# VectorE's dependent pairs as separate stages, new orders for all engines, and attention logits in five PSUM banks

**Profiler page.** How to read it: one execution, slowest core, us unless ns; L and a number is a source line. 1 busy time by engine, 2 the same in 40 slices (tenths; PEclk the granted TensorE clock), 3 DMA queues, 4 the chain that set the end, 5 groups by cost and what they waited for, 6 DMA issues and landing times.

```text
span 264.9 us, 4447 instructions; the slowest of 8 cores (260.7 to 264.9 us)
## 1 busy us (share of the span) xinstructions
PE 256.9 (97%) x1422; PEld 217.6 (82%) x1422; DVE 182.7 (69%) x477; ACT 130.6 (49%) x271; POOL 189.8 (72%) x185
## 2 busy tenths in 40 slices
PE   6998999999999999999999999999999999999995
PEld 4787988889898888888888888888878989888973
DVE  3479998998989989875855768554386526544662
ACT  2387699788989835523364333532243341222220
POOL 7076579899999999999799799796586544621320
PEclk9999999999999999999999999999999999999999
DMA  5970255081823153654153561315234100011123
GB/s 127 260 258 0 31 192 160 12 226 32 229 66 145 20 191 92 180 155 158 41 139 94 191 207 40 104 34 111 50 114 110 63 0 0 2 40 40 40 83 119
DMA packets 15213, 27.52 MB, mean 104 GB/s; under 512 B 6665, under 2 KB 6921, under 8 KB 15190
## 3 DMA queue, kind: packets, MB, share of 16 engines
q1 hardware_dynamic: 14814, 27.22, 35.3%
q10 hardware_dynamic: 376, 0.01, 0.1%
HBM read 24.18 MB, written 3.05 MB: 103 GB/s over the span
## 4 chain that ended last, share of the span: by engine, by line
PE 84%; DMA 6%; DVE 3%; ACT 3%; POOL 1%; issue 1%; SPq 1%; ACTq 0%
PE gu L988 14%; PE gu L990 14%; PE gu L989 13%; PE tr L909 9%; PE down L1012 6%; PE down L1014 6%; PE down L1013 6%; PE att L963 6%; PE down L922 4%; DMA w_in<-w_by_chunks 3%; PE att L950 3%; DMA xn<-ctx_kv 2%; PE att L947 1%; DMA spread<-w_scales 1%; ACT sp L686 1%
## 5 line engine op out<-in xcount | busy, mean ns | idle before, releaser
L988 PE MATMUL gu<-wgu_hi,xT_hi 128*128 128x512 f32 (+1 forms) x192 | 73.2, 381 | 0.6 <-DVE h L871 0.6
L990 PE MATMUL gu<-wgu_hi,xT_lo 128*128 128x512 f32 (+1 forms) x192 | 71.6, 373 | 0.0
L989 PE MATMUL gu<-wgu_lo,xT_hi 128*128 128x512 f32 (+1 forms) x192 | 71.3, 371 | 0.0
L988 PEld LDWEIGHTS gu<-wgu_hi,xT_hi 128*128 128x128 f32 x192 | 36.3, 189 | 6.9 <-issue 1.0
L990 PEld LDWEIGHTS gu<-wgu_hi,xT_lo 128*128 128x128 f32 x192 | 36.1, 188 | 6.6
L989 PEld LDWEIGHTS gu<-wgu_lo,xT_hi 128*128 128x128 f32 x192 | 36.2, 188 | 6.1
L566 POOL TENSOR_TENSOR h<-codes,scales 128x512 f32<-128x512 f16 (+2 forms) x27 | 24.0, 887 | 22.8 <-DVE codes L771 22.7
L771 DVE TENSOR_SCALAR codes<-codes 128x544 uint16<-128x544 uint16 (+3 forms) x53 | 24.9, 474 | 19.8 <-ACT codes L632 19.5
L611 POOL TENSOR_TENSOR w_in<-codes,w_spread 128x1024 f32<-128x1024 f16 (+1 forms) x16 | 35.3, 2204 | 2.4 <-DVE codes L771 2.3
L566 POOL TENSOR_TENSOR h<-h,scales 128x512 f32<-128x512 f32 (+2 forms) x27 | 24.3, 902 | 16.3 <-DVE scales L764 16.2
L603 POOL TENSOR_TENSOR w_in<-w_in,w_spread 128x1024 f32<-128x1024 f32 (+1 forms) x16 | 30.5, 1906 | 6.4 <-DMA w_in<-w_by_chunks 4.5
(11 more groups left out here) (93 smaller groups left out, 489.8 us busy)
## 6 DMA issues: line engine op xcount, KB each, us to landing
w_in<-w_by_chunks SPq DMA_DIRECT2D x15, 512.0 KB, 5.5
w_rows<-w_by_rows SPq DMA_DIRECT2D x13, 512.0 KB, 4.5
w_spread<-spread SPq DMA_DIRECT2D x6, 512.0 KB, 6.5
x<-x SPq DMA_DIRECT2D x8, 256.0 KB, 8.0
w_spread<-spread SPq DMA_DIRECT2D x8, 256.0 KB, 5.1
out<-x SPq DMA_DIRECT2D x8, 256.0 KB, 2.0
spread<-w_scales SPq DMA_DIRECT2D x26, 32.0 KB
w_rows<-w_by_rows SPq DMA_DIRECT2D x3, 256.0 KB, 3.1
```

The lines of the kernel that those rows point to most:

```text
L988: pe.matmul(dst, xT_hi[:, t, k, :], hi, start=(k == 0), stop=False)
L989: pe.matmul(dst, xT_hi[:, t, k, :], lo, start=False, stop=False)
L990: last = pe.matmul(dst, xT_lo[:, t, k, :], hi, start=False, stop=(k == KD - 1))
```

**Old kernel.**

| what | value |
| --- | --- |
| measured time, median of 3 | 284.87 us (267.91 to 285.06) |
| span of the profiled execution, slowest core | 264.9 us |
| spans of the 8 cores | 260.7 to 264.9 us, granted clock 0.999 to 1.000 |
| PE busy | 256.9 us (97%) |
| POOL busy | 189.8 us (72%) |
| DVE busy | 182.7 us (69%) |
| ACT busy | 130.6 us (49%) |
| chain that ended last | PE 84%, DMA 6%, DVE 3%, ACT 3%, POOL 1% |

**Task.**

```
def fp4_quant_dequant(x):                 # blocks of 16 along the last dim
    scale = maximum(max(abs(xb)) / 6.0, 1e-12)
    xn = xb / scale
    q = _GRID[searchsorted(_MID, abs(xn))] * sign(xn) * scale

# attention: 8 heads of 64; K, V = the two halves of ctx; Q = layernorm(x)
logits  = einsum('bhqd,bhkd->bhqk', Q * 64**-0.5, K) + b + -1e30 * (1 - mask)
x = x + tanh(g_xattn) * (softmax(logits) @ V)

# feed-forward on layernorm(x), fp4_linear quantizes both operands
h = silu(fp4_linear(xn, w_gate)) * fp4_linear(xn, w_up)
x = x + tanh(g_ffn) * fp4_linear(h, w_down)
```

**Modification.**

- On DVE, pairs and triples of instructions that wait for each other become stages of their own, with other stages between them: LN into LN and LA, Y into YR, YM and YA, Z into Z and ZA, and the three kinds of block scales into the maxima (WS, XS, HS) and the rest (WI, XI, HI).
- The tables of all five engines are rewritten.
- The logits, and with them PV, of halves 0 to 9 rotate over five PSUM banks: two of `att` and the three of `gu`; halves 10 to 15 use the two of `att` as before. GU 0 to 2 wait for the last half in their bank.
- The transposes of K become a stage (KT), and their two copies move from ACT to DVE (KC). V comes in one load to a buffer of its own instead of two. K's load stands behind two loads of x in SP's table.
- The 36 `keep_warm` matmuls ahead of PE's table go; those in the table are 56 instead of 102.
- The maxima and sums of four halves are kept instead of two.

```diff
+SCALE_STEPS = 3
...
+WIDE, EARLY_BANKS = 10, 5
+SP_BUFS, SPT_BUFS, Q_BUFS, QT_BUFS = 2, 2, 1, 1
+
+
+def bank_of_half(n):
+
+    return n % EARLY_BANKS if n < WIDE else n % 2
+
+
+def last_half_in(gu_bank):
+
+    return max((m for m in range(WIDE) if bank_of_half(m) == 2 + (gu_bank - 1) % 3), default=None)
+
+
+def half_before(n):
+
+    return max((m for m in range(n) if bank_of_half(m) == bank_of_half(n)), default=None)
...
 VECTOR_STEPS = """
-LN0 B0 WS0 SM0 LN1 SM1 WS1 LN2 Y0 Y1 SM2 WQ0 Z0 LN3 SM3 LN4 Y2 XS0 SM4 WS2 Y3 WL0 Z1 WQ1 SM5 Y4 LN5 WL1
-SM6 WS3 Y5 XQ0 WL2 XS1 SM7 WQ2 WL3 Z2 Y6 XQ1 Y7 SM8 XL0 SM9 WS4 Z3 Y8 LN6 WQ3 SM10 Y9 XL1 XS2 SM11 Z4 XS3
...
+LN0 LA0 B0 LN1 LA1 KC0 KC1 LN2 SM0 LA2 LN3 SM1 WS0 LA3 WI0 SM2 SM3 WS1 YR0 WI1 YR1 YM0 YM1 WQ0 LN4 YA0 YA1 SM4 Z0 WS2
+LA4 WI2 LN5 YR2 ZA0 YR3 YM2 SM5 YA2 YM3 LA5 WQ1 LN6 SM6 XS0 YA3 LA6 XI0 WL0 SM7 SM8 WS3 Z1 WI3 YR4 ZA1 YR5 YM4 YM5
+YA4 WL1 WQ2 SM9 YR6 YA5 XS1 Z2 XQ0 YM6 YR7 ZA2 YA6 XI1 SM10 WL2 WL3 WS4 SM11 YM7 YR8 XQ1 WI4 YM8 XL0 YR9 YA7 YM9 WQ3
...
 TENSOR_STEPS = """
-QT0 W5 SC0 W1 SC1 W5 PT0 W4 PT1 W11 PV0 W1 QT1 PV1 W2 SC2 W2 SC3 W1 QT2 W1 PT2 W5 PV2 W9 SC4 PT3 WT0 W2
-PV3 W2 PT4 W7 SC5 PV4 QT3 WT1 W8 SC6 PT5 W1 WT2 PV5 W2 PT6 W9 SC7 W1 WT3 QT4 PV6 W8 PT7 XT0 W2 PV7 SC8 W4
-SC9 W4 PT8 W3 PT9 PV8 QT5 XT1 PV9 W2 SC10 GU0 SC11 PT10 GU1 PT11 PV10 QT6 PV11 XT2 GU2 SC12 GU3 XT3 SC13
...
+W23 KT0 QT0 W3 SC0 QT1 SC1 PT0 W1 SC2 SC3 PT1 W1 PV0 W2 PV1 PT2 QT2 W6 SC4 PT3 PV2 QT3 SC5 PV3 SC6 PT4 W3 QT4 SC7 WT0
+PV4 W3 PT5 SC8 PT6 W1 WT1 PV5 W7 PT7 PV6 SC9 QT5 PT8 PV7 WT2 SC10 WT3 PV8 SC11 W1 PT9 W3 PT10 XT0 PV9 PV10 PT11 W2
+QT6 PV11 XT1 GU0 GU1 SC12 SC13 GU2 XT2 PT12 GU3 PT13 PV12 XT3 GU4 GU5 QT7 PV13 HT0 SC14 GU6 SC15 XT4 GU7 PT14 HT1 GU8
+XT5 PV14 PT15 DN0 GU9 PV15 HT2 DN1 GU10 DN2 DN3 HT3 GU11 XT6 DN4 DN5 GU12 DN6 XT7 DN7 HT4 GU13 GU14 GU15 HT5 GU16 HT6
...
-    TURNS = [("K", 0)] + [stage for stage in steps(TENSOR_STEPS) if stage[0] in TURN_TAKEN]
+    TURNS = [stage for stage in steps(TENSOR_STEPS) if stage[0] in TURN_TAKEN]
...
-        negmax, rs = columns[:, 42:50], columns[:, 50:58]
+        negmax, rs = columns[:, 42:58], columns[:, 58:74]
...
+        def logits_bank(n):
+            k = bank_of_half(n)
+            return gu[(k - 1) % 3][:, 0, :] if k >= 2 else att[:, k, :]
...
-            load_x(0)
-            sync.dma_start(k_in, ctx_kv[:, 0:D]).then_inc(k_loaded, 16)
-            load_weights(0)
-
             for stage, n in steps(SYNC_STEPS):
-                if stage == "XD" and n > 0:
+                if stage == "KD":
+                    sync.dma_start(k_in, ctx_kv[:, 0:D]).then_inc(k_loaded, 16)
+                if stage == "XD":
                     load_x(n)
                 if stage == "V":
-
-                    sync.wait_ge(zeroed, 1)
-                    for j in (0, 1):
-                        sync.dma_start(of_values(v[:, j, :])[:, :, 0:DH],
-                                       ctx_kv[:, D + HALF_COLS * j:D + HALF_COLS * (j + 1)].rearrange(
-                                           "k (h d) -> k h d", d=DH)).then_inc(v_loaded, 16)
+                    sync.dma_start(v_in, ctx_kv[:, D:2 * D]).then_inc(v_loaded, 16)
...
-            act.wait_ge(zeroed, 2)
-            act.wait_ge(turn_filled, 1)
-            for half in (0, 1):
-                rows = slice(DH * half, DH * (half + 1))
-                src = turn_bank(0)[rows, 0:PAIRS * KEYS].rearrange("p (a k) -> p a k", k=KEYS)
-                act.activation(kT[rows, :, half, :], src, ACT.Copy, scale=DH ** -0.5).then_inc(kT_made, 1)
...
-            def block_scales(buf, sc, inv, done, first):
-
+            def block_tops(buf, sc, done):
                 n = buf.shape[1] // BLOCK
                 dve.tensor_reduce(gapped_top(sc, n), blocks(buf).rearrange("p (r c) k -> p r c k", c=TOP_ROW), AX.X,
                                   ALU.max, apply_absolute_value=True).then_inc(done, 1)
-                dve.wait_ge(done, first + 1)
+
+            def block_scales(n, sc, inv, done, first):
+
                 tops, m = gapped_top(sc, n + TOP_ROW), n + TOP_ROW
                 dve.tensor_scalar(run_of(inv, m, TOP_ROW), tops, ABOVE / GRID_MAX, TINY_SCALE, ALU.mult, ALU.max
                                   ).then_inc(done, 1)
                 dve.tensor_scalar(run_of(sc, m, TOP_ROW), tops, 1.0 / (CODE * GRID_MAX), TINY_SCALE / CODE, ALU.mult,
                                   ALU.max).then_inc(done, 1)
-                dve.wait_ge(done, first + 2)
+                dve.wait_ge(done, first + 1)
                 dve.reciprocal(inv[:, 0:n], inv[:, 0:n]).then_inc(done, 1)
...
+                elif stage == "KC":
+                    rows = slice(DH * n, DH * (n + 1))
+                    src = turn_bank(TURN["KT", 0])[rows, 0:PAIRS * KEYS].rearrange("p (a k) -> p a k", k=KEYS)
+                    dve.wait_ge(zeroed, 2)
+                    dve.wait_ge(turn_filled, TURN["KT", 0] + 1)
+                    dve.tensor_scalar(kT[rows, :, n, :], src, DH ** -0.5, None, ALU.mult).then_inc(kT_made, 1)
                 elif stage == "LN":
                     m = n % 2
                     dve.wait_ge(x_loaded[n], 16)
                     if n >= 2:
+                        dve.wait_ge(ln1_aggr, n - 1)
+                    dve.bn_stats(stat1[:, 6 * m:6 * m + 6], x1[:, n, :]).then_inc(ln1_stats, 1)
+                elif stage == "LA":
+                    m = n % 2
+                    dve.wait_ge(ln1_stats, n + 1)
+                    if n >= 2:
                         dve.wait_ge(q_made, n - 1)
-                    norm_statistics(x1[:, n, :], stat1[:, 6 * m:6 * m + 6], mv1[:, 2 * m:2 * m + 2],
-                                    ln1_step, 2 * n)
+                    dve.bn_aggr(mv1[:, 2 * m:2 * m + 2], stat1[:, 6 * m:6 * m + 6]).then_inc(ln1_aggr, 1)
                 elif stage == "SM":
-                    tops, logits = negmax[:, HALF * (n % 2):HALF * (n % 2 + 1)], of_keys(att[:, n % 2, 0:HALF_KEYS])
+                    tops, logits = negmax[:, HALF * (n % 4):HALF * (n % 4 + 1)], of_keys(logits_bank(n)[:, 0:HALF_KEYS])
                     dve.wait_ge(logits_ps, n + 1)
                     dve.tensor_reduce(tops, logits, AX.X, ALU.max, negate=True).then_inc(maxima_made, 1)
-                elif stage == "Y":
+                elif stage == "YR":
+                    m = n % 4
+                    dve.wait_ge(pv_ps, n + 1)
+                    if n >= 4:
+                        dve.wait_ge(att_scaled, n - 3)
+                    dve.reciprocal(rs[:, HALF * m:HALF * (m + 1)], of_values(logits_bank(n)[:, 0:HALF_COLS + HALF])[:, :, DH]
+                                   ).then_inc(rs_made, 1)
+                elif stage == "YM":
+                    m = n % 4
+                    values, factors = of_values(logits_bank(n)[:, 0:HALF_COLS + HALF]), rs[:, HALF * m:HALF * (m + 1)]
+                    dve.wait_ge(rs_made, n + 1)
+                    dve.tensor_tensor(values[:, :, 0:DH], values[:, :, 0:DH],
+                                      factors[:, :, None].broadcast_to([P, HALF, DH]), ALU.mult).then_inc(att_scaled, 1)
+                elif stage == "YA":
                     t, j = divmod(n, 2)
-                    half = x1[:, t, HALF_COLS * j:HALF_COLS * (j + 1)]
-                    values, factors = of_values(att[:, j, 0:HALF_COLS + HALF]), rs[:, HALF * j:HALF * (j + 1)]
-                    dve.wait_ge(pv_ps, n + 1)
-                    dve.reciprocal(factors, values[:, :, DH]).then_inc(rs_made, 1)
-                    dve.wait_ge(rs_made, 2 * n + 1)
-                    dve.tensor_tensor(values[:, :, 0:DH], values[:, :, 0:DH],
-                                      factors[:, :, None].broadcast_to([P, HALF, DH]), ALU.mult).then_inc(rs_made, 1)
-                    dve.wait_ge(rs_made, 2 * n + 2)
-                    by_heads = half.rearrange("p (h d) -> p h d", d=DH)
-                    dve.tensor_tensor(by_heads, values[:, :, 0:DH], by_heads, ALU.add).then_inc(x1_made, 1)
+                    half = x1[:, t, HALF_COLS * j:HALF_COLS * (j + 1)].rearrange("p (h d) -> p h d", d=DH)
+                    dve.wait_ge(att_scaled, n + 1)
+                    dve.tensor_tensor(half, of_values(logits_bank(n)[:, 0:HALF_COLS + HALF])[:, :, 0:DH], half, ALU.add
+                                      ).then_inc(x1_made, 1)
...
-            keep_warm(16)
-            pe.wait_ge(k_loaded, 16)
-            for p in range(PAIRS):
-                last = pe.transpose(turn_bank(0)[:, p * KEYS:(p + 1) * KEYS], k_in[:, p * P:(p + 1) * P],
-                                    ident[0:KEYS, 0:KEYS])
-            last.then_inc(turn_filled, 1)
-            keep_warm(20)
-            pe.wait_ge(kT_made, 2)
...
+                elif stage == "KT":
+                    pe.wait_ge(k_loaded, 16)
+                    for p in range(PAIRS):
+                        last = pe.transpose(turn_bank(TURN["KT", 0])[:, p * KEYS:(p + 1) * KEYS],
```

(141 more changed lines are left out.)

100 lines of the change are left out of this document (49 added, 51 removed).

**Effect.** Faster: a run takes 3.8% less time than it did.

The changed kernel takes 258.12 us (257.88 to 258.23, four runs). The four runs of the kernel before beside it have a median of 276.39 us; some executions of a program on eight cores come out slower whatever the kernel, two of these four did (284.87 and 285.06 us), and all ratios leave them out. The ratio is 0.9619 (95% interval 0.956 to 0.9677), that is 3.8% faster; the times of the other two, 267.27 and 267.91 us, by themselves give 0.965, which lies inside the interval.

A forecast was written before the change was run, and what follows sets the result against it. PE was taken to bound the kernel, with DVE pacing attention; the first gate/up matmul stays at about the same time, and 3.8 us less PE work behind it takes 267.9 us to 264 us, range 258 to 282.

The forecast's parts named there:

- DVE paces the attention and fillers alone bring nothing: In attention DVE is busy 14.55 of 15 us from 25 to 40 us; fewer fillers bring nothing by themselves.
- 3.8 us less for PE behind the first gate/up matmul: Behind the first gate/up matmul: attention done earlier takes 3.8 us off PE, all on the path.
- The list: Attention stages newly ahead of the first gate/up matmul: two PV, 2.1 us; one SC and two PT, about 1.7 us.
- DVE's work ahead of the first low half of x grows by 5 us: DVE in attention: an estimated 5 us more, won back where it idled; first gate/up matmul at about the same time.
- The strongest way to the other side: Behind the first gate/up matmul: late weights or x tiles idle PE some 8 us net, 272 us; over 2% slower: 0.12.
- The sum: Whole kernel: 3.8 us off 267.9 us, the lowest time of before, gives 264 us.

**Why the direction was right and the size too small.**

The main cause of the 3.8% is the place of DVE's dependent instructions in the new order. From 25 to 40 us DVE is busy 14.55 of 15 us in the kernel before and sets the pace of the attention, and an instruction that waits for its neighbour's result starts 0.12 to 0.14 us later than one that doesn't. The changed table puts other work into 31 such places ahead of the first low half of x, which the first gate/up matmul needs. With these pairs joined again and all else kept, the kernel took 264.06 us, a ratio of 0.9916 instead of 0.9619, and the first gate/up matmul started 4.8 us later (51.5 against 46.7 us).

Point by point, as the prediction had it:

- DVE paces the attention and fillers alone bring nothing: right. With 56 fillers instead of 138 in the kernel before, the ratio was 1.0047 (0.9999 to 1.0095); PE then idled 2.65 us of the 15 from 25 to 40 us on a core at full clock, with DVE at 14.62 us. It didn't say that the fillers also hold the clock: on three of the cores it fell to 0.974 to 0.980 of full in the mean.
- 3.8 us less for PE behind the first gate/up matmul, from attention done ahead of it: right in mechanism. From its start to the end the median core took 207.9 us instead of 211.3, 3.4 us less. That the size is so close is partly luck. The list left out one stage, the four transposes of the seventh tile's q (QT6). By PE's busy time up to 85 us one logits stage is 1.06 us (11.0 and 5.9 us for 16) and one stage of transposed exponentials 0.62 us (8.7 us for 14), so one and two of them are 2.3 us and not 1.7. The trace has 33 matmuls fewer behind the first gate/up matmul on the slowest core (1026 against 1059), and PE busy there 3.7 us less (204.15 against 207.85 us).
- DVE's work ahead of the first low half of x grows by 5 us, won back only where DVE idled, so the first gate/up matmul starts at about the same time: this step failed. The stages were counted rightly, and 5 us fit them as they would stand with their pairs joined: with the pairs joined again DVE was busy 40.59 us up to that point, 5.8 us more than in the kernel before (34.83 us). In the changed kernel it was busy 36.79 us, only 2.0 us more, and 3.1 us less of idle time (8.60 against 11.67 us) more than made up for that. The prediction looked for the gain in the idle time alone. Most of what the splitting gives comes out of the busy time: neighbours that don't wait for each other overlap by 0.09 us, and of the 0.14 us for one that waits only 0.04 us are idle time.
- The same step left out how long PE's own work is from the first low half of x to the first gate/up matmul. That was 6.3 us in the kernel before and 2.8 us in the changed one, on every core.
- The strongest way to the other side, PE idling behind the first gate/up matmul for late weights: it didn't come. PE is busy 15.00 us from 55 to 70 us and 29.83 of 30 us from 70 to 100 us, with POOL at 14.10 and 29.22 us.
- The sum: 3.8 us off 267.9 us was forecast, for 264 us, and within 2% was held likelier (0.48) than faster by more (0.40). 258.12 us were measured, 9.5 us below the mean of 267.27 and 267.91 us. That the range, which reached down to 258 us, holds it by 0.12 us is luck.

So the 4.5 us at the first gate/up matmul are 1.04 us at the first low half of x (44.87 to 43.83 us) and 3.44 us of PE's work from there on. In the kernel before PE still had eight stages there, two of logits and two products with V among them (SC9, PT8, PT9, PV8, QT5, XT1, PV9, SC10), and nine fillers; in the changed one four (PT11, QT6, PV11, XT1) and two fillers. These 3.44 us don't come from the pairs: with the pairs joined again the stretch is 2.8 us too, and with the fillers back as well. They go with the new orders and their banks, which put that attention work earlier. What the pairs do is pay for it: joined, the first low half of x comes at 48.67 us, 3.8 us later than in the kernel before, as DVE has more to do ahead of it; apart, it comes 1.0 us earlier.

The other parts are conditions of it. Five banks for the first eight halves, K's copies on DVE and V's single load in the old order gave 1.0019 (0.9999 to 1.0039). The fillers put back into the new order cost 1.3 points (0.9752), since PE then has no idle time left from 25 to 55 us. The pairs set apart in the old order, by moving nearly every dependent stage one place, cost 5.9%, and with five banks and 56 fillers besides 3.4%. What stays open is what the banks alone are worth in the new order: its PE table has SC2 and SC3 ahead of PV0, and a half's bank is free only behind its YA, so that it can't run on two banks as it stands; such a kernel was not tried. The new tables of PE, ACT, POOL and SP, the order of the loads among them, were not told apart either. The kernel with the pairs joined also shifts a few stages against each other, and how much of its loss comes from that beyond two YA (0.7 us) that come ahead of the first low half of x isn't separated.

**What to carry to other kernels.**

When an in-order engine is full, look at the start-to-start times of its neighbours in the timeline and not only at its idle time: a wait for the engine's own last result can hide in the busy share. Put independent work into such places, but only in a table written for it; a dependent stage pushed back blindly delays the other engines and costs far more than the gap. Filler matmuls that are free in one order can be on the path in the next, and taking them away where PE would then idle can cost the clock, so both are to be looked at again after each reordering.

**What was not expected of the hardware.**

- A semaphore wait of DVE on its direct predecessor costs 0.12 to 0.14 us from start to start, behind a short instruction as behind a long one: 0.47 against 0.33 us for the 128x256 tensor_tensor, 1.25 against 1.13 us behind the 128x1024 reduction. The Trainium skill (VectorE: DVE Perf Modes, section "The DRAIN you can't avoid") has eight tensor_copies take 13.88 us with a semaphore after each or only after the last, and says that the semaphore costs nothing extra there; here, where the next instruction waits for it, the rows differ, and they decide.
- With 56 fillers in the old order the granted clock of one core fell to 0.50 (1.2 GHz) from 16 to 24 us, after PE had been busy 0.77 of 2 us from 12 to 14 us, while others of the same program stayed at 1.00. In the changed kernel, with as few fillers but real work in their places, the slowest core stayed at 1.00 throughout, though core 0, with PE busy 0.61 of 2 us from 10 to 12 us, had 0.56 from 12 to 14 us and 0.87 in the mean of 12 to 25 us. By the Trainium skill (TensorE: Matmul & The Clock Gate, section "What's actually happening") the clock gate follows how busy PE has been recently; the two cores that fell and their rows agree.
